# Cached keys turned by a DRAM round trip and VectorE in place of TensorE, in an attention kernel over paged caches

### What does this kernel compute?

```python
x = x + (x @ W.T + b + (x @ A[adapter]) @ Bm[adapter] * 2)     # per sequence a rank-16 adapter
q, k, v = x @ Wq.T, x @ Wk.T, x @ Wv.T
q, k = rope(rmsnorm(q, wq), pos), rope(rmsnorm(k, wk), pos)    # pos = seqlen[b] + token
kc, vc = k_cache[table].reshape(8, 512, 8, 128), v_cache[table].reshape(8, 512, 8, 128)
k_all, v_all = concat(kc, k), concat(vc, v)                    # 16 pages of 32 rows, then the 128 new rows
p = softmax(q @ k_all.T / sqrt(128) + mask)                    # cached rows at or past seqlen[b] are masked
x = x + (p @ v_all) @ Wo.T
```

### Which lines change?

- Cached keys are no longer turned on TensorE. SyncE stores the gathered key half to a DRAM scratch and loads it back in 32x32 order with four DMAs; one VectorE transpose of 32x32 blocks turns them in SBUF, and their high and low parts are made from there. Gathers run three steps ahead, all index lists being made once.
- The rotation of new keys goes from VectorE to GpSimd. Of four normalisations of the probabilities GpSimd keeps three and ScalarE takes one. Squares for the norms are placed later, and the query norm (`rms_q`) opens the step that uses it.
- The splits of the weights are divided anew among VectorE, GpSimd and their places in a head's steps.
- In a head's last step `project_out` goes behind the first two scores, and the next queries' projection behind all four.
- The adapter's buffers are four slots of 32 partitions.

```diff
@@ sync
+            def store_pages(s):
+                slot = s % 2
+                sp.wait_ge(kv_in[slot], arrived(s))
+                sp.dma_start(k_bounce[slot], kv_raw[:, slot, :, 0:D]).then_inc(k_out[slot], 16)
+            def load_blocks(s):
+                slot = s % 2
+                sp.wait_ge(k_out[slot], arrived(s))
+                if s:
+                    sp.wait_ge(kcT_done, s)
+                blocks = k_bounce[slot].rearrange("(u r) t (i a) -> i (r t) u a", u=NPP, a=PSIZE)
+                for i in range(PGRP):
+                    sp.dma_start(k_blocks[i * PSIZE:(i + 1) * PSIZE].rearrange("p (u a) -> p u a", a=PSIZE), blocks[i]).then_inc(k_in, 16)
...
+            for s in range(HK * B - 3):
...
+                turn_pages(s + 3)
@@ tensor, a step
-                    if project_next:
-                        transpose_cache(s + 1, bn)
-                        project_q(bn, g + 1 if bn == 0 else None)
+                    if bn == 0:
+                        pe.wait_ge(o_lo, s)
+                        project_out()
+                    elif project_next:
+                        project_q(bn, None)
                     scores(s, b, 2)
                     scores(s, b, 3)
+                    if bn == 0 and project_next:
+                        project_q(bn, g + 1)
                     if project_next:
                         project_kv(bn)
...
                         pe.wait_ge(o_lo, s)
-                        if project_next:
-                            pe.wait_ge(kc_lo, s + 2)
                         project_out()
@@ vector
+            def transpose_cache(a, b):
+                dve.wait_ge(k_in, PGRP * 16 * (a + 1))
+                if a:
+                    dve.wait_ge(kc_lo, a)
+                v.transpose(k_turned[:].rearrange("p (t u r) -> p u r t", t=CT, u=CT * CT),
+                            k_blocks[:].rearrange("p (u r t) -> p u r t", u=CT * CT, t=CT)).then_inc(kcT_done, 1)
@@ vector, a step
                     maximum(s, b, 0)
-                    if finish_before:
+                    if finish_before and bn:
                         split_o(s - 1)
+                    if project_next:
+                        transpose_cache(s + 1, bn)
                     maximum(s, b, 1)
                     inverse(s, 0)
...
                     if project_next:
                         cache_lo(s + 1, bn)
...
+                        maximum(s, b, 2)
+                        maximum(s, b, 3)
+                        inverse(s, 1)
                         rope_q2(s + 1, bn)
-                    inverse(s, 2)
+                        inverse(s, 2)
+                        inverse(s, 3)
...
-                        rope_k(s + 1, bn)
@@ scalar, a step
                     exp(s, b, 3)
...
+                    normalise(s, 3)
...
                         copy_kv(s + 1, bn)
+                        square_k(s + 1, bn, squares)
+                        square_q(s + 1, bn, (0,), squares)
@@ gpsimd, a step
+                    if s:
+                        rms_q(s, b)
                     if project_next:
...
                         split_v(s + 1, bn)
...
+                        gather(s + 3)
                     normalise(s, 0)
+                    if bn:
+                        rope_q1(s + 1, bn)
                     normalise(s, 1)
-                    normalise(s, 3)
-                    if project_next:
-                        rms_of(s + 1, bn)
+                    normalise(s, 2)
...
+                    if project_next:
+                        rope_k(s + 1, bn)
+                        rms_k(s + 1, bn)
```

More of the change, by code:

```diff
@@ L52 @@
 WARM = 14
+WQKV_POOL, WQKV_DVE = (0, 2), (1, 3)
+WO_POOL, WO_DVE = (0, 3), (1, 2)
+HALF_O = REP // 2
 TWO_PI = 2 * np.pi
@@ L94, in cond_resid_kernel @@
         idx_f = sb("idx_f", [P, B])
-        idx = sb("idx", [P, B], I32)
+        idx = sb("idx", [P, HK, B], I32)
+        k_blocks = sb("k_blocks", [P, L])
+        k_turned = sb("k_turned", [P, L])
         table_diff = sb("table_diff", [P, B, CT - 1])
@@ L145, in cond_resid_kernel @@
         b_idx = sb("b_idx", [P, B], I32)
[L146 to L150, removed]
+        NB = 4
+        h_all = sb("h_all", [P, P])
+        b_all = sb("b_all", [P, HID])
+        h_b = [h_all[slot * PSIZE:slot * PSIZE + R + 1] for slot in range(NB)]
+        b_b = [b_all[slot * PSIZE:slot * PSIZE + R + 1] for slot in range(NB)]
         lw, lw_hi, lw_lo = wo_raw, wo_hi, wo_lo
@@ L172, in cond_resid_kernel @@
         key_pos = wo_raw[:, 0]
+        squares_0 = [rot2[:, h * D:(h + 1) * D] for h in range(1 + REP)]
+        squares = [b_all[:, h * D:(h + 1) * D] for h in range(REP)] + [h_all[:]]
+        k_bounce = nc.dram_tensor("k_bounce", (2, P, CT, D), F32).ap()
         kv_quads = kv.rearrange("(r t) n -> r (t n)", t=CT)
@@ L189, in cond_resid_kernel @@
         dve_step = sem("dve_step")
-        ss_biased = sem("ss_biased")
-        idx_step = sem("idx_step")
+        ss_q_biased = sem("ss_q_biased")
+        ss_k_biased = sem("ss_k_biased")
+        k_out = [sem("k_out0"), sem("k_out1")]
+        k_in = sem("k_in")
         angles_ready = sem("angles_ready")
@@ L226, in cond_resid_kernel @@
         vnew_lo = sem("vnew_lo")
-        sq_ready = sem("sq_ready")
-        rs_ready = sem("rs_ready")
+        sq_q_ready = sem("sq_q_ready")
+        sq_k_ready = sem("sq_k_ready")
+        rs_q_ready = sem("rs_q_ready")
+        rs_k_ready = sem("rs_k_ready")
         q_cos = sem("q_cos")
@@ L305, in _ @@
             sp.dma_start(xT_b[B - 1], xT[B - 1]).then_inc(xT_in[B - 1], 16)
+            turn_pages(1)
+            turn_pages(2)
             sp.wait_ge(lin_done, B)
             sp.dma_start(wo_raw[:], wo[0]).then_inc(wo_in, 16)
[L308 to L313, removed]
+            for s in range(HK * B - 3):
+                g, b = s // B, s % B
+                if g < HK - 1 and b == 0:
+                    sp.wait_ge(wqkv_lo_pool, (g + 1) * HALF_K)
+                    sp.wait_ge(wqkv_lo_dve, (g + 1) * HALF_K)
+                    sp.dma_start(wqkv_raw[:], wqkv[g + 1]).then_inc(wqkv_in, 16)
+                if g < HK - 1 and b == 2:
+                    sp.wait_ge(wo_lo_pool, (g + 1) * HALF_O)
+                    sp.wait_ge(wo_lo_dve, (g + 1) * HALF_O)
+                    sp.dma_start(wo_raw[:], wo[g + 1]).then_inc(wo_in, 16)
+                turn_pages(s + 3)
             for b in range(B):
@@ L353, in lora_out @@
                 pe.wait_ge(h_ready, b + 1)
-                pe.matmul(lin_bank[b], h_b[:, b % 4], b_b[b % NB], start=False, stop=True).then_inc(lin_done, 1)
+                pe.matmul(lin_bank[b], h_b[b % NB], b_b[b % NB], start=False, stop=True).then_inc(lin_done, 1)
             def transpose_x1(b):
@@ L377, in project_kv @@
                 mm.then_inc(projkv_done, 1)
[L379 to L383, removed]
             def transpose_q(a):
@@ L418, in transpose_p @@
                     if t == 0:
-                        pe.wait_ge(prob_ready, s * REP + h + 1)
+                        if h < REP - 1:
+                            pe.wait_ge(prob_pool, s * (REP - 1) + h + 1)
+                        else:
+                            pe.wait_ge(prob_act, s + 1)
                     mm = pe.transpose(ps_s[:, t % 4, h * P:(h + 1) * P], prob[:, h, t * P:(t + 1) * P], eye[:])
@@ L428, in times_v @@
                        t == 0, t == NT - 1).then_inc(pv_done, 1)
-            pe.wait_ge(warm_ready, 1)
+            pe.wait_ge(ones_ready, 1)
             for n in range(WARM):
-                pe.matmul(ps_o[:, 0:P], ones[:], ones[:], start=True, stop=True)
+                pe.matmul(ps_o[:, 0:P], h_all[:], h_all[:], start=True, stop=True)
             for b in range(EARLY):
@@ L468, in group @@
                         pe.wait_ge(x1lo_ready, B)
-                    if project_next:
-                        transpose_cache(s + 1, bn)
-                        project_q(bn, g + 1 if bn == 0 else None)
+                    if bn == 0:
[3 more added lines that the diff above has]
+                        project_q(bn, None)
                     scores(s, b, 2)
                     scores(s, b, 3)
+                    if bn == 0 and project_next:
+                        project_q(bn, g + 1)
                     if project_next:
                         project_kv(bn)
-                    if finish_before:
[L477 to L480, removed]
+                    if bn == 0:
+                        pass
+                    elif finish_before:
+                        if b == 1:
+                            pe.wait_ge(wo_lo_pool, (g + 1) * HALF_O)
+                            pe.wait_ge(wo_lo_dve, (g + 1) * HALF_O)
                         pe.wait_ge(o_lo, s)
-                        if project_next:
-                            pe.wait_ge(kc_lo, s + 2)
                         project_out()
@@ L547, in copy_q, with square_q @@
                 nc.scalar.activation(qk[:, 0:QW], ps_r[:, PROJ_Q], ACT.Copy).then_inc(q_copied, 1)
```

(179 more changed lines are left out.)

86 lines of the change are left out of this document (42 added, 44 removed).

### What did one profiled run look like?

The page is one execution under the profiler, slowest core; times in us unless marked ns, Lnnn a source line. Parts: engine busy times, 40 slices in busy tenths (PEclk is TensorE's granted clock), DMA queues, the critical chain, the costliest instruction groups (busy, mean ns, idle before and its releaser), DMA issues.

```text
span 1164.0 us, 19770 instructions
## 1 busy us (share of the span) xinstructions
PE 1151.6 (99%) x6892; PEld 1016.9 (87%) x6892; DVE 926.0 (80%) x2309; ACT 758.3 (65%) x2017; POOL 700.0 (60%) x765
## 2 busy tenths in 40 slices
PE   8999999999999999999999999999999999999997
PEld 6688888888888888888888888888888888888886
DVE  7787778887888778878788778887788877887775
ACT  4366676666677567766667657666676665775663
POOL 6765567555765557556576556655675655755551
PEclk9999999999999999999999999999999999999999
DMA  7141102201022102120121110221021111011100
GB/s 238 63 170 37 37 19 91 73 19 37 25 85 73 38 22 88 39 72 19 37 91 55 37 37 19 91 73 36 20 78 51 55 37 37 19 37 55 43 22 28
DMA packets 16696, 64.17 MB, mean 55 GB/s; under 512 B 2131, under 2 KB 2387, under 8 KB 14550
## 3 DMA queue, kind: packets, MB, share of 16 engines
q0 software_dynamic: 9728, 34.08, 9.7%
q1 hardware_dynamic: 6726, 28.58, 6.6%
q10 hardware_dynamic: 144, 0.26, 0.1%
HBM read 60.82 MB, written 2.10 MB: 54 GB/s over the span
## 4 chain that ended last, share of the span: by engine, by line
PE 95%; DVE 2%; DMA 1%; ACT 0%; issue 0%; POOL 0%; POOLq 0%; SPq 0%; DVEq 0%; ACTq 0%
PE ps_r L274 13%; PE ps_r L276 13%; PE ps_r L275 13%; PE ps_s L420 12%; PE ps_s L274 7%; PE ps_s L276 6%; PE ps_s L275 6%; PE ps_o L274 6%; PE ps_o L276 6%; PE ps_o L275 6%; PE ps_r L382 2%; PE ps_r L389 2%; PE ps_r L394 1%; DMA kv_raw<-kv,idx 0%; DMA small_i<-ints 0%
## 5 line engine op out<-in xcount | busy, mean ns | idle before, releaser
L936 POOL TENSOR_SCALAR prob<-prob,inv_sum 128x640 f32<-128x640 f32 x256 | 247.7, 974 | 232.4 <-DVE inv_sum L827 232.4
L816 DVE CUSTOM_DVE_ANT_0 prob<-ps_s,mask 128x640 f32<-128x640 f32 x256 | 209.5, 818 | 169.3 <-PE ps_s L276 169.3
L579 ACT ACTIVATE prob<-prob,neg_max,rs 128x640 f32<-128x640 f32 x256 | 236.4, 923 | 102.9 <-DVE neg_max L822 92.3
L588 ACT ACTIVATE pT_hi<-ps_s 128x512 fp32r<-128x512 f32 x256 | 139.3, 599 | 127.3 <-PE ps_s L420 127.3
L274 PE MATMUL ps_r<-wqkv_hi,x1T_hi 128*128 128x512 f32 (+1 forms) x512 | 178.2, 348 | 0.0
L276 PE MATMUL ps_r<-wqkv_hi,x1T_lo 128*128 128x512 f32 (+1 forms) x512 | 172.9, 338 | 0.0
L275 PE MATMUL ps_r<-wqkv_lo,x1T_hi 128*128 128x512 f32 (+1 forms) x512 | 172.0, 336 | 0.0
L680 DVE TENSOR_TENSOR pT_lo<-ps_s,pT_hi 128x512 fp32r<-128x512 f32 x256 | 164.1, 682 | 7.1 <-ACT pT_hi L588 2.1
L420 PEld LDWEIGHTS ps_s<-eye,prob 128*128 128x128 f32 x1280 | 147.5, 140 | 20.1 <-POOL prob L936 1.5
L420 PE MATMUL ps_s<-eye,prob 128*128 128x128 f32 x1280 | 160.9, 272 | 1.1 <-POOL prob L936 1.1
L274 PE MATMUL ps_s<-kT_hi,qT_hi 128*128 128x320 f32 x512 | 158.1, 309 | 0.9 <-DVE row_max L816 0.6
(11 more groups left out here) (169 smaller groups left out, 2717.6 us busy)
## 6 DMA issues: line engine op xcount, KB each, us to landing
wqkv_raw<-wqkv SPq DMA_DIRECT2D x8, 1536.0 KB, 7.5
wo_raw<-wo SPq DMA_DIRECT2D x8, 1024.0 KB, 4.9
out<-acc SPq DMA_DIRECT2D x8, 256.0 KB, 2.0
wo_raw<-WT SPq DMA_DIRECT2D x4, 256.0 KB, 4.4
acc<-x SPq DMA_DIRECT2D x1, 1024.0 KB, 5.6
kv_raw<-kv,idx POOLq DMA_INDIRECT x64, 4.4
acc<-x SPq DMA_DIRECT2D x4, 256.0 KB, 3.5
acc<-xT SPq DMA_DIRECT2D x3, 256.0 KB, 5.0
```

The source lines that it names most:

```text
L579: nc.scalar.activation(prob[:, h], prob[:, h], ACT.Exp, scale=rs[:, b % 2, h:h + 1], bias=neg_max[:, h:h + 1], accum_out=row_sum[:, h:h + ...
L588: nc.scalar.activation(pT_tiles[t][0], ps_s[:, t % 4], ACT.Copy).then_inc(p_hi, 1)
L816: v.tensor_tensor_reduce(out=prob[:, h].rearrange("p (a n) -> p a n", a=2), in0=ps_s[:, 2 * (h % 2):2 * (h % 2) + 2, 0:NH], in1=mask[:, b] ...
L936: q.tensor_scalar(prob[:, h], prob[:, h], inv_sum[:, h:h + 1], 1.0, ALU.mult, ALU.mult).then_inc(prob_ready, 1)
```

### How long did it take before?

| | before |
|---|---|
| time, median of 3 (lowest to highest) | 1166.21 us (1165.56 to 1173.15) |
| profiled execution: time, span | 1165.87 us, 1164.0 us |
| TensorE busy | 1151.6 us (99%) |
| VectorE busy | 926.0 us (80%) |
| ScalarE busy | 758.3 us (65%) |
| GpSimd busy | 700.0 us (60%) |
| granted TensorE clock | 1.0 |
| DMA moved | 64.17 MB in 16,696 packets |
| chain that ended last | PE 95%, DVE 2%, DMA 1% |

### What did the forecast say?

TensorE was taken to bound the kernel. From 1166 us, 29 us of transposes leaving TensorE were subtracted and 6 us added, with 4 to 8 us estimated lost in the prologue: 1143 us, range 1134 to 1166.

### What happened to the run time?

About level: a run takes 0.41% less time than it did.

The changed kernel takes 1163.13 us (median of 20, 1161.27 to 1165.60), the kernel before 1167.18 us (median of 20). The ratio is 0.9959, interval 0.9946 to 0.9971: 0.4% faster, where 2% was forecast. The profiled execution has a span of 1160.7 us, against 1164.0 us before.

The account below looks back on a forecast made before the run.

Parts of the forecast that it names:

- What bounds the kernel: Whole kernel: TensorE, busy 1151.6 of 1164.0 us; only what leaves it or newly makes it wait can move the time.
- What the turn takes off TensorE: Each of 64 steps: four transposes of cached keys leave TensorE, saving 0.45 us a step, 29 us in all.
- the projections moved in a head's last step stay the same matmuls and save nothing: A head's last step, on TensorE: moving the projections leaves the same matmuls, so nothing is saved.
- A delay of about a microsecond still fits: Softmax behind the last scores: 4.2 us to hide it in, 2.8 us needed, so about a microsecond's delay fits.
- 0.7 us or a little more: VectorE, ahead of the last three maxima: estimated length of its one added pass over 128x512.
- The short wait feared for the key rotation on GpSimd: Late in the step: key rotation on GpSimd may cost a short wait; no size given.
- Transfers: Keys to DRAM and back in 128-byte runs, prefetched by about one step of 17 us: expected to fit.
- Prologue: Before the first scores: a round trip through DRAM is newly needed, estimated to lose 4 to 8 us.
- The rival of a wait in every step: Turned keys or later maxima late, TensorE waits 1 us every step: 1201 us; slower by over 1% given 0.12.

### Why was the prediction wrong?

**What bounds the kernel: right.** TensorE set the time before, and what newly made it wait is what kept the time up; 53 of the 64 steps now take 16.73 to 16.79 us.

**What the turn takes off TensorE: right in size.** Forecast were 0.45 us a step; ordinary steps went from 17.17 to 16.74 us, 0.43.

**The failing step: "the projections moved in a head's last step stay the same matmuls and save nothing".** The prediction counted the new order of that step as free, since TensorE's work is the same, and its sum has no term for the weight splits placed anew there. That step is what cost most. It takes 18.97 us, not the 16.72 that the sum implied: 7 x 2.25 = 15.8 us of the 20 us by which the forecast of 1143 us missed. This is the main cause of the small gain: with the load and the splits of the next heads' weights left out and that step ordered like all others, it took 16.74 us and the kernel 1144.87.

Order and splits share the loss, and their shares do not add up. With only the load and the splits left out (head 0's weights used throughout), the last step took 18.25 us and the kernel 1156.80: in the new order the splits, on VectorE ahead of the third maximum, on GpSimd ahead of the query norm and on ScalarE, cost 0.72 us a time. Without them the new order still cost 1.51 us a time, and 1.8 us in the kernel's very last step, where no matmul is left behind the last scores to hide the softmax. But with that step ordered like the others and all splits kept in it, it took 19.30 us and the kernel 1161.96: the projection then waits for the weights, and GpSimd's splits hold up the query norm that the first maximum needs. So either one alone is enough to lose 1.5 to 2.6 us. The changed kernel with the old order and the splits moved out of that step was not tried; with the turn alone, where order and splits are as before, the last step took 0.5 us more than the ordinary ones (17.70 against 17.16).

How the order costs it is read from the trace, not from a run that changes this alone. The queries are copied only 0.5 us ahead of the first turned probabilities, against 4.8 us in the next step (328.84 and 329.34, 343.50 and 348.27); that copy then releases GpSimd's and VectorE's rotation passes together, and VectorE's second one takes 1.50 us beside GpSimd's 1.51, against 0.41 in other steps. TensorE, whose order is fixed, waits for the rotated queries and the new values' low part behind them, and then for the splits of the probabilities that stand behind both on VectorE. The Trainium skill, "SBUF — State Buffer", section "Who interferes with whom", states that a VectorE instruction with two SBUF inputs contends with a GpSimd instruction that reads SBUF, and that the order of issue decides who blocks. The trace agrees: GpSimd's pass began first (329.50 against 329.80), and VectorE's ended 0.3 us behind it.

**"A delay of about a microsecond still fits" and "0.7 us or a little more" for VectorE's new pass: wrong.** The pass took 1.10 us. With the turn alone, everything else as before, the kernel took 1182.65 us: TensorE waited 22.6 us in all for GpSimd's normalised probabilities, and its ordinary steps stayed at 17.16 us. The 4.2 us behind the last scores were read as 1.4 us of slack from three durations added up. The trace of the kernel before shows almost none: GpSimd's last two normalisations end at 568.28 us, and TensorE, at its 0.11 us a transpose, is due to turn that last head's probabilities at about 568.45 (an estimate from the sixteen transposes that start at 568.12 and end in 1.74 us):

```profile
566.12 2.16 POOL L936 TENSOR_SCALAR prob<-prob,inv_sum 128x640 f32<-128x640 f32 x2 [1.68 <-DVE inv_sum L827]
```

The changed kernel hides the pass in ordinary steps because of the other parts, taken together: one normalisation on ScalarE, the key rotation on GpSimd, squares and norms placed later. Which of them does most was not tried. The short wait feared for the key rotation on GpSimd came to 0.2 us, once.

**Transfers: right.** The store and reload added 169,000 packets, and VectorE's new transpose waited for none of them.

**Prologue: right in size, the reason not shown.** Forecast were 4 to 8 us for a round trip through DRAM; the first scores start 5.6 us later. But VectorE's first transpose started right behind the addition ahead of it, at 49.60 us, and did not wait for the blocks. That addition itself came 3.3 us later than before, and the transpose, the wait for its copy and slower copies of the key positions added the rest. Loading the input slice that VectorE waits for ahead of the key blocks moved the first scores by only 0.4 us. So the size owes something to luck, and why the input comes later stays open.

**The rival of a wait in every step** came true for the turn alone, at about 0.43 us a step in ordinary steps, and not for the whole change.

### What carries over to other kernels?

When TensorE is full, price a moved matmul by its consumers, and a moved split by what then stands behind it: ask when its result is now copied, and what stands behind that copy on each engine before TensorE's next fixed wait. Check the rarest step by itself (here one in eight) with a table of step lengths: an average hides that 56 steps gained and 7 gave half of it back. And count slack behind a chain from the first start to the last end in the timeline, not from the sum of its durations; with the turn alone, the gain and the loss of one step were both 0.43 us.

### What did the runs show of the hardware?

VectorE's transpose of 128x512 float32 in 32x32 blocks took 1.10 us, against 0.68 us for a subtraction of that shape. The Trainium skill, "VectorE: DVE Perf Modes", section "The three transpose paths", says that VectorE turns 32x32 blocks only, never a full 128x128. No run here tests that; the kernel places the blocks by its round trip through DRAM.

A wait of TensorE can cost more than its length. In the changed kernel's prologue it waited 4.19 us. The granted clock was 1.00 from 50 to 56 us, 0.60 from 56 to 59 us, in which TensorE had nothing to do, and 0.50, the 1.2 GHz level, from 59 to 63 us. The four transposes right behind the wait took 1.12 us, where they take 0.60 in a steady step:

```profile
59.25 1.12 PE L419 MATMUL ps_r<-eye,rot 128*128 128x128 f32 x4 [4.19 <-DVE v_lo L724]
```

In the kernel's very last step TensorE waited three times (1.04, 0.96 and 0.63 us), and the granted clock was 0.50 from 1146 to 1148 us. Without the weights' load and splits the waits were the same to 0.01 us, but the clock stayed at 1.00. The thirteen transposes behind the third wait, first in the changed kernel, then in that run:

```profile
1146.12 2.97 PE L452 MATMUL ps_s<-eye,prob 128*128 128x128 f32 x13 [0.63 <-ACT prob L615]
```

```profile
1141.32 1.64 PE L448 MATMUL ps_s<-eye,prob 128*128 128x128 f32 x13 [0.63 <-ACT prob L611]
```

That makes the 1.0 us by which this step differs between the two (24.45 and 23.44 us); it is not a gain of the splits left out.

GpSimd's power of 128x4 elements took 1.83 us in the step where VectorE split weights beside it and 1.03 us in the next; no run tried the two apart:

```profile
318.82 1.83 POOL L993 TENSOR_TENSOR rs<-ssb,minus_half 128x4 f32<-128x4 f32 x1
...
337.04 1.03 POOL L993 TENSOR_TENSOR rs<-ssb,minus_half 128x4 f32<-128x4 f32 x1
```
